# A three-stage Perceiver block on eight cores: round one's softmax, folding and gates in another order, and with them the position remainder, the experts' transposes and the weight loads

## The chip, the cores and the metric

One Trainium2 chip, eight cores. Each core works on one of the eight batch elements with a copy of all weights; the cores do not exchange data. The time is that of the slowest core, in microseconds (us) of device time: 128.86 us, the median of two runs (128.76 and 128.97).

## The reference, cut to what matters

```python
# stage 1: three rounds of slot attention against a context P of 1601 rows (x is 64 tokens of 256)
Pn = rmsnorm(P, input_norm_w);  k = Pn @ Wk.T;  v = Pn @ Wv.T
for _ in range(3):
    q = rmsnorm(slots, slot_norm_w) @ Wq.T
    attn = softmax(einsum('bkd,bmd->bkm', q, k) * D**-0.5, axis=-2)      # over the 64 slots
    attn = attn / (sum(attn, axis=-1) + EPS)                             # over the context
    slots = gru_cell(einsum('bkm,bmd->bkd', attn, v), slots, wih, whh, bih, bhh)
x = x + slots
# stage 2: attention of 16 heads of 64 over the 64 tokens, with contextual positions
G = sigmoid(sim);  Pos = min(reverse_cumsum(G), 63)
E = q @ pos_emb;  w = Pos - floor(Pos)
sim = sim + w * E[ceil(Pos)] + (1 - w) * E[floor(Pos)]
x = x + softmax(sim) @ v @ Wout + b_out
# stage 3: 8 experts (256 -> 2*512 -> 256), the two best of each token, all experts computed
hidden = silu(gate_out) * up_out;  expert_out = hidden @ down_w
x = x + sum(of the two best, weighted)
```

Ahead of each stage stands a layer norm.

## The kernel before

Every engine has its own program, written out by hand, and runs it strictly in that order; semaphores tie them together. Nothing is planned by a scheduler.

**Stage 1.** The context lies in 13 tiles of 128 rows (12 full, a tail of 65), 64 slots beside each. `parts` cuts them in three: tiles 0 to 3, 4 to 7 and 8 to 12; `groups` cuts the third again in three and two tiles. In round one (`s == 0`) TensorE turns the context in pairs of tiles (`turn_context(0)` to `turn_context(6)`, L705), ScalarE and VectorE split it into two float16 halves (L418, L1236), and TensorE computes scores of each part (`scores`, L630). VectorE scales them (`read`, L1114), takes maxima (`peak`, L1120) and makes a bias (`shift_of`, L1127), which needs the inverse row norms `rinv` that GpSimd makes (`row_norms`, L365 and L367, from sums of squares of which some are made by GpSimd, L375, and added by VectorE, `square_sums`, L1241). ScalarE then takes one exponential for each tile (L472). In rounds two and three the second part has another form: GpSimd makes the table `rr` of products (`row_table`, L382), VectorE scales by it (`read_scaled`, L1134) and subtracts the maxima (`shift_down`, L1139), ScalarE takes one exponential over all four tiles (L481), and VectorE adds up (`total`, L1144). For each group VectorE inverts (L1151), weighs (L1156) and multiplies (`attend`, L1161, which sets `a_done`), and TensorE multiplies it with the context (`update`, L789).

In round one only, TensorE also folds Wv into the input weights of the recurrent cell: `fold_values(e)`, L676, two halves of 128 rows, each of 512 and 256 columns in float32; ScalarE and VectorE split the products into float16 halves (L438 and L439; L1274 and L1276). They stand behind `scores(s, 2)` and ahead of `update`. The state's share of the gates (`gate_of_state`, L749 for the biases and L757) is multiplied in float32 in round one; in later rounds it takes three float16 passes of the split weights `whh16` (L630), which ScalarE and VectorE make in round one (L433, L1207), a half of the rows at a time. TensorE's order behind `update` in round one is: gate 0, the transpose of the update (L832), gate 2, the update's share of gates R and N (L630), gate 1, the update's share of gate Z. The new state (`new_state`, L1219 to L1230) follows `z_full`.

**Stage 2.** VectorE turns the positions into shifts (L1330 to L1346) and bit masks (L1322), and moves the table `tab` by a predicated copy for each of five bits and two halves of the heads (`shift_pick`, L1386), with a copy on ScalarE between two bits (`move`, L573). Between the first two bits VectorE makes the fractional rest `fr` of the position (`rest`, L1351, twice). TensorE runs products of zeros (`idle`, L637) meanwhile, and then adds the table entry and the two neighbours to the scores (`into_scores`, L895), the latter once `neighbours` (L1406, L1408) has made them.

**Stage 3.** For each expert TensorE makes the up product (`up`, L970), turns the hidden values (`turn_hidden`, two transposes, L978), and makes the down product (`down`, L987). ScalarE takes the tanh (L614) and copies the turned values out (`take_hidden`, L608); VectorE makes silu and the share (L1461, L1478). In the loop the order is up(e+3), turn(e+1), down(e).

**Loads.** SyncE issues nearly all loads on one queue, in this order: the input, the context, Wv and the cell's weights, the attention's weights, and the experts, 1.5 MB each (`gu` 1024 KB and `dn` 512 KB). Experts 0 to 3 have buffers of their own and wait for nothing. Expert 4 waits for `aw_lo`, expert 5 for `h_ready` of the last round (the end of stage 1), expert 7 for `k_proj`.

## Time and profile before

| what | value |
|---|---|
| median of the runs | 128.86 us |
| the profiled execution, its time | 128.53 us |
| its span on the slowest core (core 1) | 126.7 us |
| spans of the eight cores | 123.9 to 126.7 us; the second slowest, core 4, 126.2 us |
| TensorE busy | 113.4 us, 89% |
| VectorE busy | 73.4 us, 58% |
| ScalarE busy | 56.0 us, 44% |
| GpSimd busy | 20.7 us, 16% |
| moved by DMA | 21.24 MB |

Stage 1 runs to about 67 us (round one to 38, round two to 52), stage 2 to about 98, stage 3 to the end. TensorE's busy time holds 28.5 us of products of zeros (L637), so its share says little of what bounds a stage. The chain of waits is the view that tells which engine is late at each point; its share by engine is PE 52%, issue 25%, DVE 17%, ACT 3%, POOL 1%. Times below are counted from the start of core 1's span.

### The profile page before, as it was taken

Reading aid. Unit: us, or ns where it says so; the run is one execution under the profiler, and the core shown is the slowest. Engines: PE = TensorE matmul, PEld = TensorE weight load, DVE = VectorE, ACT = ScalarE, POOL = GpSimd, SP = SyncE. Lnnn points to the kernel's source line nnn. Section 1 sums busy time; section 2 is a strip of 40 time slices with the busy share of each in tenths; the row PEclk is TensorE's granted clock in tenths of the full one; section 3 lists DMA queues with packets and bytes.
Section 4 is the critical chain, followed back from the end, with each engine's and each line's share of the span. In section 5 each row is a group of like instructions: output and inputs, shape, how many; then the busy total and the mean of one; then the engine's idle time right before and its main releaser. Section 6 shows DMA issues by size and latency. Waiting matters only on the chain.

```text
span 126.7 us, 3237 instructions; the slowest of 8 cores (123.9 to 126.7 us)
## 1 busy us (share of the span) xinstructions
PE 113.4 (89%) x1299; PEld 72.7 (57%) x1299; DVE 73.4 (58%) x256; ACT 56.0 (44%) x177; POOL 20.7 (16%) x31
## 2 busy tenths in 40 slices
PE   6999955999998889896998999949899999999992
PEld 2547845559967776496753593417273324555571
DVE  5277697783573982759556229999724583323310
ACT  4004899865353994359940225260530124222220
POOL 4040166300002109230480000000001000000000
PEclk9999997798899999999999999999999999999999
DMA  2989999999999994000003999997000000000000
GB/s 49 243 232 311 323 363 346 311 319 362 319 325 349 335 308 167 0 5 0 5 0 119 314 291 288 304 367 313 3 0 0 5 0 0 0 0 0 8 0 21
DMA packets 4927, 21.24 MB, mean 168 GB/s; under 512 B 942, under 2 KB 1457, under 8 KB 3505
## 3 DMA queue, kind: packets, MB, share of 16 engines
q1 hardware_dynamic: 4767, 20.78, 50.9%
q10 hardware_dynamic: 146, 0.26, 0.7%
q8 instruction: 10, 0.16, 0.6%
q14 instruction: 4, 0.03, 0.1%
HBM read 20.97 MB, written 0.07 MB: 166 GB/s over the span
## 4 chain that ended last, share of the span: by engine, by line
PE 52%; issue 25%; DVE 17%; ACT 3%; POOL 1%; POOLq 0%; DVEq 0%
PE bank L970 11%; PE bank L637 7%; PE bank L987 6%; PE bank L789 6%; PE bank L630 6%; PE bank L676 5%; PE bank L757 2%; PE bank L978 2%; DVE e L1114 2%; DVE mx L1120 2%; PE bank L658 2%; DVE arena L1236 1%; DVE e L1161 1%; PE bank L719 1%; PE bank L666 1%
## 5 line engine op out<-in xcount | busy, mean ns | idle before, releaser
L637 PE MATMUL bank<-idle 128*128 128x512 f16 x104 | 28.5, 411 | 3.4 <-DVE arena L1386 1.7
L637 PEld LDWEIGHTS bank<-idle 128*128 128x128 f16 x104 | 10.1, 107 | 15.6 <-issue 4.5
L472 ACT ACTIVATE e<-e,shift,rinv 128x64 f32<-128x64 f32 x31 | 13.2, 428 | 1.0 <-DVE shift L1127 1.0
L789 PE MATMUL bank<-arena,e 128*64 128x129 f32 x156 | 10.3, 287 | 2.2 <-DVE e L1161 2.2
L630 PE MATMUL bank<-q,arena 128*128 128x64 f16 x234 | 8.8, 199 | 2.7 <-DVE arena L1236 2.6
L789 PEld LDWEIGHTS bank<-arena,e 128*64 128x64 f32 x156 | 9.0, 142 | 3.3 <-DVE e L1161 3.0
L357 POOL TENSOR_TENSOR aqk<-aqk 128x1024 f16<-128x1024 f32 x4 | 8.4, 2136 | 11.6 <-ACT aqk L464 5.9
L630 PEld LDWEIGHTS bank<-q,arena 128*128 128x128 f16 x234 | 8.0, 102 | 3.5 <-DVE arena L1236 3.1
L614 ACT ACTIVATE arena<-bank 128x256 f32<-128x256 f32 x8 | 3.1, 384 | 15.4 <-PE bank L970 15.4
L1461 DVE SCALAR_TENSOR_TENSOR arena<-arena,bank 128x256 f32<-128x256 f32 x8 | 3.4, 419 | 10.7 <-ACT arena L614 10.7
L350 POOL TENSOR_TENSOR ln_r<-ln_var,minus_half 128x1 f32<-128x1 f32 x3 | 1.7, 554 | 35.2 <-DVE ln_var L1029 35.2
L970 PE MATMUL bank<-gu_early,arena 128*64 128x512 f32 x32 | 7.3, 597 | 0.0
L676 PE MATMUL bank<-arena 128*128 128x512 f32 (+1 forms) x16 | 6.2, 543 | 0.0
L630 PE MATMUL bank<-h,arena 128*128 128x64 f16 x108 | 4.9, 193 | 1.2 <-DVE h L1226 0.9
L472 ACT ACTIVATION_READ_ACCUMULATOR e<-e,shift,rinv 128x1 f32 x31 | 5.8, 187 | 0.0
L630 PEld LDWEIGHTS bank<-h,arena 128*128 128x128 f16 x108 | 4.1, 98 | 2.6 <-DVE h L1226 1.9
L1114 DVE TENSOR_TENSOR e<-bank,rb 128x256 f32<-128x256 f32 (+1 forms) x7 | 3.1, 446 | 3.6 <-ACT rb L452 2.4
L390 POOL TENSOR_TENSOR hr<-hms,minus_half 64x1 f32<-64x1 f32 x3 | 1.6, 545 | 21.6 <-DVE hms L1091 21.6
L1236 DVE TENSOR_TENSOR arena<-bank,arena 128x512 f16<-128x512 f32 (+1 forms) x7 | 4.4, 646 | 1.2 <-ACT arena L418 1.2
L676 PEld LDWEIGHTS bank<-arena 128*128 128x128 f32 x16 | 3.3, 216 | 2.5 <-issue 2.4
L1161 DVE TENSOR_TENSOR e<-e,rw 128x256 f32<-128x256 f32 (+2 forms) x12 | 4.5, 375 | 0.4
L573 ACT ACTIVATE arena<-arena 128x132 f32<-128x132 f32 (+3 forms) x8 | 2.6, 369 | 4.6 <-DVE arena L1386 4.6
(201 smaller groups left out, 219.9 us busy)
## 6 DMA issues: line engine op xcount, KB each, us to landing
gu_early<-in_gu SPq DMA_DIRECT2D x4, 1024.0 KB, 22.5
aqk<-in_aqk SPq DMA_DIRECT2D x1, 2048.0 KB, 18.7
dn_early<-in_dn SPq DMA_DIRECT2D x4, 512.0 KB, 23.1
aqk<-in_gu SPq DMA_DIRECT2D x2, 1024.0 KB, 10.4
arena<-in_gu SPq DMA_DIRECT2D x2, 1024.0 KB, 12.9
arena<-in_ctx_main SPq DMA_DIRECT2D x3, 516.0 KB, 8.1
av<-in_av SPq DMA_DIRECT2D x1, 1024.0 KB, 21.1
wo<-in_wo SPq DMA_DIRECT2D x1, 1024.0 KB, 21.3
```

The source lines that it names most:

```text
L357: pool.tensor_tensor(aqk16[:, w, 1, c], aqk32[:, w, c], aqk16[:, w, 0, c], ALU.subtract).then_inc(aw_lo, 1)
L472: ins = act.activation(e32[:, t], e32[:, t], ACT.Exp, scale=rinv[:, t:t + 1], bias=shift[:, t:t + 1], accum_out=sm[:, t:t + 1])
L630: ins = pe.matmul(out, stat(a, c), mov(b, c), start=(first and i == 0), stop=(last and i == len(todo) - 1))
L637: pe.matmul(bank[:, b, :], idle16[:, 0:P], idle16[:], start=True, stop=True)
L676: last = pe.matmul(out, wv[:, o, e * P:(e + 1) * P], wihT[:, o, g0:g1], start=(o == 0), stop=(o == C - 1))
L789: last = pe.matmul(U[c * N:(c + 1) * N], e32[:, t], X[:, t, c], start=(t == 0), stop=(t == MT - 1))
L970: last = pe.matmul(UP[e % UPS][h * N:(h + 1) * N], x3T[:, c * N:(c + 1) * N], gu_of(e)[:, c, h].rearrange("p g n -> p (g n)"), start=(c == 0),
L987: last = pe.matmul(OUT[c * N:(c + 1) * N], hidT[:, e % 2, j, h * N:(h + 1) * N], dn_of(e)[:, f, c], start=(e == 0 and f == 0), stop=(e == ...
L1114: dve.tensor_tensor(e32[:, t0:t1], SC[k], rb[:].unsqueeze(1).broadcast_to([P, t1 - t0, N]), ALU.mult).then_inc(sc_read, 1)
L1161: dve.tensor_tensor(e32[:, t0:t1], e32[:, t0:t1], bc(rw[:, t0:t1]), ALU.mult).then_inc(a_done, 1)
L1236: dve.tensor_tensor(XT16[:, 1, :, t0 * P:t1 * P], XTP[g], XT16[:, 0, :, t0 * P:t1 * P], ALU.subtract).then_inc(XT_lo, 1)
L1461: dve.scalar_tensor_tensor(sg[:, e % 2], th[:, e % 2], 1.0, UP[e % UPS][:, 0:FH], ALU.add, ALU.mult).then_inc(sg_done, 1)
```

## The change

- **Second group in round one.** It takes the form that rounds two and three have: `row_table(0)` on GpSimd (between the norms of part 1 and the last squares), `read_scaled`, `shift_down` and one wide exponential, then `total`.
- **Fold.** `fold_values(e, part)` now makes one product (512 or 256 columns). The first, (0, 0), stands ahead of `scores(0, 2)`, the other three behind it. ScalarE takes both parts of half 0 between the wide exponential and the last five, VectorE its two parts between the groups, and the parts of half 1 on either side of `take_update`.
- **Gates.** `whh16` is made a gate at a time (512 columns instead of 768), gate 1 first; gate 1 of round one then uses the float16 form. Gate 2's low half, and the attention weights' first scaling, move into round two.
- **Rest.** `rest` is gone from VectorE. ScalarE casts `even` to float32 (in the place of the copy of `v32`, which goes ahead of the moves), and TensorE adds it to the position with two products of 512 columns in bank 1; `neighbours` reads that sum with its signs turned.
- **Turns.** The hidden values are turned in pairs (0, 1), (2, 3), (4, 5), then 6 and 7 alone, behind the down products.
- **Loads.** All experts wait for the end of stage 1.

```diff
             for e in range(E):
-                if e == LATE:
+                if e == 0:
+
+                    sp.wait_ge(h_ready, ITERS + 1)
+                elif e == LATE:
 
                     sp.wait_ge(aw_lo, 2 * C)
-                elif e == LATE + 1:
-
-                    sp.wait_ge(h_ready, ITERS + 1)
...
                     row_norms(1)
+                    row_table(0)
...
-                if s:
-                    exponentials_at_once(s)
-                else:
-                    exponentials(s, 1)
+                exponentials_at_once(s)
+                if s == 0:
+                    high_ih(0, 0)
+                    high_ih(0, 1)
                 exponentials(s, 2)
                 if s == 0:
-                    for c in range(C):
-                        high_ih(c)
-                    high_hh(0)
+                    high_ih(1, 0)
+                    high_ih(1, 1)
+                    high_hh(1)
...
+            act.wait_ge(v_proj, 1)
+            act.activation(v32, VP, ACT.Copy).then_inc(v_taken, 1)
             for g in range(2):
                 move(g, 0)
-            act.wait_ge(v_proj, 1)
-            act.activation(v32, VP, ACT.Copy).then_inc(v_taken, 1)
+
+            act.wait_ge(mask_made, 3)
+            act.activation(fr, even[:, :, 0:N], ACT.Copy).then_inc(even_cast, 1)
...
                     turn_context(6)
+                    fold_values(0, 0).then_inc(ih_full, 1)
                     scores(s, 2)
-                    fold_values(0)
-                    fold_values(1)
+                    pe.wait_ge(sc_read, 1)
+                    fold_values(0, 1).then_inc(ih_full, 1)
+                    fold_values(1, 0).then_inc(ih_full, 1)
+                    fold_values(1, 1).then_inc(ih_full, 1)
...
             idle(3, 22)
-            pe.wait_ge(picked, 7)
-            idle(3, 6)
+
+            pe.wait_ge(even_cast, 1)
+            pe.matmul(REST, ident, pos, start=True, stop=False)
+            pe.matmul(REST, ident, fr, start=False, stop=True).then_inc(rest_made, 1)
+            idle(3, 2)
+            pe.wait_ge(picked, 8)
+            idle(3, 3)
...
             for e in range(E):
                 if e + UPS < E:
                     up(e + UPS)
-                if e + 1 < E:
-                    turn_hidden(e + 1)
                 down(e)
+                if e in (1, 3):
+                    turn_hidden((e + 1) // 2)
+                elif e in (4, 5):
+                    turn_hidden(e - 1)
...
-                    for g in range(len(groups)):
-                        if g == 2:
-                            row_rms(TA, MR)
+                    invert(s, 0)
+                    weigh(s, 0)
+                    attend(s, 0)
+                    shift_of(s, 2)
+                    total(s)
+                    invert(s, 1)
+                    weigh(s, 1)
+                    attend(s, 1)
+                    row_rms(TA, MR)
+                    low_ih(0, 0)
+                    for g in range(2, len(groups)):
                         invert(s, g)
                         weigh(s, g)
                         attend(s, g)
+                        if g == 2:
+                            low_ih(0, 1)
...
-                    read(s, 1)
+                    low_context(6)
+                    row_rms(0, TA)
+                    read_scaled(s)
                     peak(s, 1)
-                    low_context(6)
+                    shift_down(s)
                     square_sums(1, MT - ST)
-                    shift_of(s, 1)
...
-            for g in range(2):
-                shift_pick(0, g)
-            half(0, rest)
-            half(1, rest)
```

TensorE in round one, from the last two transposes of the context to the update; `bank<-q,arena` are scores, `bank<-arena 128x512` and `128x256` the fold. Before:

```order
L705 MATMUL bank<-const,arena 128x128
L630 MATMUL bank<-q,arena 128x64 [waits q_hi,XT_lo]
L630 MATMUL bank<-q,arena 128x64 x19
L630 MATMUL bank<-q,arena 128x64 [waits q_lo]
L630 MATMUL bank<-q,arena 128x64 x9
L676 MATMUL bank<-arena 128x512 [waits rb_ready,sc_read,in_wih,in_wv]
L676 MATMUL bank<-arena 128x512
L676 MATMUL bank<-arena 128x256 x2
L676 MATMUL bank<-arena 128x512 [waits rb_ready,sc_read,in_wih,in_wv]
L676 MATMUL bank<-arena 128x512
L676 MATMUL bank<-arena 128x256 x2
L789 MATMUL bank<-arena,e 64x129 [waits tail_clear,rms_done,a_done]
```

The same place of the changed kernel:

```order
L718 MATMUL bank<-const,arena 128x128
L689 MATMUL bank<-arena 128x512 [waits rb_ready,in_wih,in_wv]
L689 MATMUL bank<-arena 128x512
L644 MATMUL bank<-q,arena 128x64 [waits q_hi,XT_lo]
L644 MATMUL bank<-q,arena 128x64 x19
L644 MATMUL bank<-q,arena 128x64 [waits q_lo]
L644 MATMUL bank<-q,arena 128x64 x9
L689 MATMUL bank<-arena 128x256 [waits in_wih,rb_ready,in_wv,sc_read]
L689 MATMUL bank<-arena 128x256
L689 MATMUL bank<-arena 128x512 [waits rb_ready,in_wih,in_wv]
L689 MATMUL bank<-arena 128x512
L689 MATMUL bank<-arena 128x256 [waits rb_ready,in_wih,in_wv]
```

Two of the eight products of the fold now stand ahead of the 30 products of the last scores, six behind them.

VectorE in round one, from the second part's scores to the first group's weights (`e<-bank,rb` is `read`, `arena<-bank,arena` the context's low half, `ms<-aqk` the sum of squares, `rw` the weights). Before:

```order
L1114 TENSOR_TENSOR e<-bank,rb 128x256 [waits sc_full,rb_ready]
L1120 TENSOR_REDUCE mx<-e 128x4 [waits sc_read]
L1236 TENSOR_TENSOR arena<-bank,arena 128x2x128 [waits XT_hi]
L1241 TENSOR_REDUCE ms<-aqk 128x2 [waits sq_done]
L1127 SCALAR_TENSOR_TENSOR shift<-mx,rinv 128x4 [waits rinv_ready,peaked]
L1103 SCALAR_TENSOR_TENSOR arena<-ms_eps,rinv 128x8 x2
L1114 TENSOR_TENSOR e<-bank,rb 128x320 [waits sc_full,rb_ready]
L1120 TENSOR_REDUCE mx<-e 128x5 [waits sc_read]
L1127 SCALAR_TENSOR_TENSOR shift<-mx,rinv 128x5 [waits rinv_ready,peaked]
```

The same place of the changed kernel:

```order
L1281 TENSOR_TENSOR arena<-bank,arena 128x2x128 [waits XT_hi]
L1131 SCALAR_TENSOR_TENSOR arena<-ms_eps,rinv 128x8 [waits rinv_ready]
L1131 SCALAR_TENSOR_TENSOR arena<-ms_eps,rinv 128x8
L1162 TENSOR_TENSOR e<-bank,rr 128x256 [waits sc_full,rr_done]
L1148 TENSOR_REDUCE mx<-e 128x4 [waits sc_read]
L1167 TENSOR_TENSOR e<-e,mx 128x256 [waits peaked]
L1286 TENSOR_REDUCE ms<-aqk 128x2 [waits sq_done]
L1142 TENSOR_TENSOR e<-bank,rb 128x320 [waits sc_full,rb_ready]
L1148 TENSOR_REDUCE mx<-e 128x5 [waits sc_read]
L1187 RECIPROCAL sm<-sm 128x4 [waits exp_done]
L1192 TENSOR_TENSOR rw<-sm,rinv 128x4 [waits inverted]
L1197 TENSOR_TENSOR e<-e,rw 128x256 [waits weighed]
```

The last low half of the context comes first, the second part's scores wait for the table `rr`, and the sum of squares stands behind `shift_down`.

## Rows read from the trace of the kernel before

**Rows 1.** Chain that ended last, round one: start us, length us, what
```profile
20.53 1.78 PE bank L630 x30
22.31 6.01 PE bank L676 x16
28.32 3.57 PE bank L789 x52
...
35.41 0.89 PE bank L757 x8
```

**Rows 2.** Instructions in order of time, round one: start, us, engine, line, shapes
```profile
14.62 0.86 PE L630 MATMUL bank<-q,arena 128*128 128x64 f16 x24
...
19.56 1.18 POOL L375 TENSOR_TENSOR aqk<-arena 128x256 f32<-128x256 f32 x2
20.77 0.69 DVE L1241 TENSOR_REDUCE ms<-aqk 128x2 f32<-128x512 f32 x1 [0.30 <-POOL aqk L375]
22.20 1.20 POOL L367 TENSOR_TENSOR rinv<-ms_eps,minus_half 128x5 f32<-128x5 f32 x1
24.08 0.44 ACT L472 ACTIVATE e<-e,shift,rinv 128x64 f32<-128x64 f32 x1 [0.59 <-DVE shift L1127]
26.79 0.29 DVE L1161 TENSOR_TENSOR e<-e,rw 128x128 f32<-128x128 f32 x1
27.27 0.75 DVE L1274 SCALAR_TENSOR_TENSOR arena<-bank,iw_ws,arena 128x512 f16<-128x512 f32 x1 [0.19 <-ACT arena L439]
```

**Rows 3.** Core 1 by stretch: length, busy us (PE, PEld, DVE, ACT, POOL), PEclk, DMA, GB/s
```profile
22.00:23.00 1.00, 1.00 (x7) 0.60 (x5) 0.17 (x1) 1.00 (x7) 0.92 (x2) 0.50 0.97 303
31.00:32.00 1.00, 1.00 (x17) 0.79 (x13) 0.06 (x1) 0.00 (x0) 0.00 (x0) 0.81 1.03 369
```

**Rows 4.** Line L676 on core 0: ns min/median/max, first and last start us
```profile
L676 PE MATMUL bank<-arena x16: 379/486/676, 20.2 to 25.3; 128*128 128x512 f32 x8, 128*128 128x256 f32 x8
```

**Rows 5.** Instructions in order of time, round two
```profile
40.67 0.22 ACT L452 ACTIVATE rb<-bank 128x64 f32<-128x64 f32 x1 [1.34 <-PE bank L719]
...
40.97 0.61 POOL L382 TENSOR_TENSOR rr<-rinv,rb 128x256 f32<-128x256 f32 x1 [0.82 <-ACT rb L452]
...
43.12 0.41 DVE L1139 TENSOR_TENSOR e<-e,mx 128x256 f32<-128x256 f32 x1
...
46.03 2.20 PE L789 MATMUL bank<-arena,e 128*64 128x129 f32 x36 [0.16 <-DVE e L1161]
```

**Rows 6.** Instructions in order of time, stage 2
```profile
78.25 4.92 PE L637 MATMUL bank<-idle 128*128 128x512 f16 x22
...
81.50 0.75 DVE L1351 SCALAR_TENSOR_TENSOR arena<-arena 128x256 f32<-128x256 int16 x2
81.86 0.58 ACT L578 ACTIVATE arena<-bank 128x512 f32<-128x512 f32 x1
...
86.20 2.98 PE L895 MATMUL bank<-arena,const 128*128 128x256 f32 x12
...
87.18 1.59 PEld L895 LDWEIGHTS bank<-arena,const 128*128 128x128 f32 x8 [0.36 <-DVE arena L1406]
```

**Rows 7.** Chain that ended last, stage 3: start us, length us, what
```profile
117.62 1.72 PE bank L970 x8
119.33 0.37 PE bank L978 x2
```

**Rows 8.** Instructions in order of time: the context's transposes
```profile
13.69 1.09 PE L705 MATMUL bank<-const,arena 128*128 128x128 f32 x8
...
15.32 0.63 PE L705 MATMUL bank<-const,arena 128*128 128x128 f32 x4
```

**Rows 9.** Core 1 by stretch, columns as in rows 3
```profile
69.00:87.00 18.00, 16.07 (x210) 9.38 (x208) 12.30 (x43) 6.41 (x19) 0.55 (x1) 1.00 1.00 322
```

**Rows 10.** The page, 40 slices of 3.17 us: granted clock in tenths, GB/s moved
```profile
PEclk9999997798899999999999999999999999999999
...
GB/s 49 243 232 311 323 363 346 311 319 362 319 325 349 335 308 167 0 5 0 5 0 119 314 291 288 304 367 313 3 0 0 5 0 0 0 0 0 8 0 21
```

141 lines of the change are left out of this document (80 added, 61 removed).

## The prediction

> **What bounds the kernel now.** I read three views. First the chain of waits, from its end backwards: it is the list of who was late. In round one it lies on TensorE without a break from 20.53 us to the last gates: 30 score products, the fold (6.01 us), the update's 52 passes (3.57 us), the gates, the last of them behind 36.30 us [rows 1]. Second, the instructions in order of time beside it: the last weights that the update needs are ready at 27.08 us (26.79 + 0.29) [rows 2], but TensorE starts on the update at 28.32 only, since the fold stands ahead [rows 1]. So in this round the softmax of ScalarE and VectorE is hidden under a fold that could have been done earlier. Third, the stretches: ahead of 20.53 us TensorE has nothing to do for some 2 us (it waits for the last low half of the context), and after that gap it works at a granted clock of 0.50, half of 2.4 GHz [rows 3]; the page has 0.7 for the two slices from 19 to 25.3 us [rows 10]. On core 0 the same fold runs from 20.2 us to the end of its last product at about 25.6, 5.4 us for it [rows 4]; core 1 pays 0.6 us more there, and 0.7 us more in the scores (1.78 us for 30 products, where 24 took 0.86 us) [rows 1, 2]. In stage 3 TensorE is busy to the end, up, turn, down [rows 7]. In stage 2 the chain goes through VectorE's picks and then TensorE's additions to the scores [rows 6].
>
> **Fold and second group.** I lay the changed order out on core 1's clock; up to 18.5 us nothing moves. TensorE: the first fold product is a third of 5.4 us (1024 of 3072 columns) = 1.8 us, 18.5 to 20.3. Scores of part 3: 30 × 0.036 us = 1.1 us, to 21.4. The other three fold products, 3.6 us, to 25.0. Now the update can start at 25.0 if its weights are there.
>
> VectorE and GpSimd decide that. `rinv` of part 2 is ready at about 19.6, when GpSimd went on to its squares [rows 2]. The table `rr` takes 0.61 us [rows 5], to 20.25. VectorE, which has by then done the last low half, scales and takes maxima, each an operation over 256 columns like `shift_down`'s 0.41 us [rows 5], 0.45 with its handover, and starts `shift_down` itself at 21.17; the sum of squares cannot start before GpSimd's two squares, now 20.25 to 21.45 (1.18 us [rows 2]): 21.5 to 22.2 instead of 20.77 to 21.46. That makes the third `rinv` (an estimated 0.35 for the sum ahead of it, and 1.20 us [rows 2]) ready at 23.75 instead of 23.40. `shift_of` of part 3 was about 0.2 us ahead of the exponential that it released at 24.08 [rows 2], at 23.9; it stays at about 23.8, and ScalarE's last five exponentials start at 24.08 as before [rows 2]. The wide exponential replaces four single ones (4 × 0.43 us) and, with the two copies of fold half 0, lies before 24.08 in time that ScalarE had. So the 0.35 us by which `rinv` is later fits into what it had to spare against the maxima; were that cover gone it would cost up to 0.35.
>
> Behind that VectorE has more than before between the groups: `total` (0.44 us, a reduction of 256 columns) and the two low halves of the fold (the longer 0.75 us, or 0.67 to the next one's start [rows 2], the shorter an estimated 0.4). I get the first group's weights at 23.8, the second's at 25.1, the third's at 26.8 and the last's at 27.75 instead of 27.08. TensorE: 16 passes a group at 0.061 us (36 in 2.20 [rows 5]) = 1.0 us: group one to 26.0, group two to 27.0, group three's 12 passes to 27.75, group four's 8 to 28.3. The update ends at **28.3 instead of 31.89: 3.6 us less**. I take 3.5 for the handovers. The bounds: with TensorE at 0.81 as at 31 us before [rows 3] the last 20 passes cost 0.25 more; a VectorE late by a whole low half (0.67) costs that.
>
> Queued behind `take_update` is the low part of (1, 1), and gate 2 on TensorE waits for it. It needs ScalarE's copy, which follows the exponentials (24.08 + 5 × 0.43 = 26.2, and about 1.1 us for the two copies: 27.3), so it is not late: it is done at about 29.4, while TensorE makes gate 0, and gate 2 follows as before.
>
> **Gates.** Gate 1's eight float32 passes took 0.89 us on the chain [rows 1]; twelve float16 products take 12 × 0.036 = 0.43 us [rows 2]. **0.45 us less.** Its low half must be there: ScalarE makes the high one before the update is turned, VectorE the low one (the same operation over 512 columns took 0.75 us [rows 2]) behind the update's low half, about 0.5 us before TensorE arrives. If it is late, up to 0.75 us comes back. The parts that move into round two fall where both engines wait: VectorE for the norm and `rb`, ScalarE 1.34 us ahead of `rb` [rows 5], into which one scaling of 1024 columns fits (0.58 us for 512 [rows 6], so at most 1.16). Cost nil, at most 0.3 us each. Round one: 3.5 + 0.45 = **4.0 us**.
>
> **Rest.** VectorE issues two operations less, 0.85 us from the first's start to the next instruction (0.75 busy [rows 6] and a handover). But the next pick then waits for ScalarE: its cast takes the place of a copy of 0.58 us [rows 6], and the moves of the next bit start behind it, which I make 0.2 us of lateness. Left: 0.65 us on VectorE. TensorE must be in time too: 22 idle products end at 82.95 (78.25 + 22 × 0.213, by 4.92 us for the group with its drain [rows 6]), the two new float32 products take 2 × 0.9 = 1.8 us (as a 512-column fold product), five idle ones 1.1 us: 85.8, when the first table entry can be added (86.20 before [rows 6]). The two entries end at 86.65; the first neighbours went in at 87.18 [rows 6]. **0.55 us less**, now bound by TensorE. Bounds: 0 if TensorE is 0.5 us late, 0.65 if it is not.
>
> **Turns.** A turn holds the down products back by 0.37 us for two transposes [rows 7]. Eight transposes took 1.09 us and four 0.63 [rows 8], so one adds 0.115 us, and 0.37 - 0.23 = 0.14 us is the turn-round itself. Three turn-rounds of eight fall away: **0.4 us less**. The copy of 512 columns (about 0.6 us) has an up product of 1.72 us [rows 7] to hide under.
>
> **Loads.** 12.6 MB (8 × 1.5 MB) now start when stage 1 ends, at 67.1 - 4.0 = 63.1 us. Before, 6 MB of them did, at 322 GB/s between 69 and 87 us [rows 9]. With 2 us to the first bytes and that rate the last lands at 65 + 39 = 104 us; the last up product began at 117.62 [rows 7], now 112.6. Each earlier expert has more room. Nothing waited for a load behind these in the queue, so their leaving the first 50 us gives nothing that I can price. Cost nil, with 8 us of cover. Rate needed: 12.6 MB in 47.5 us = 265 GB/s.
>
> **Sum.** 4.0 + 0.55 + 0.4 = 5.0 us. The profiled execution took 128.53 us (span 126.7 on core 1), so 123.5; the median of the runs is 0.33 above that execution, so **123.8 us**. The second slowest core's span is 0.5 us shorter and its order the same, so it does not cap the gain.
>
> **The rivals.**
> *The half-clock stretch stays.* Should the slowest core's clock still be 0.50 for some 3.5 us after 20 us, the scores cost 0.7 and the fold 0.6 more, and the update starts later by that: 123.8 + 1.3 = 125.1. For it: core 1's clock is still 0.50 at 22 us, 1.5 us after work came back [rows 3]. Against: the gap that came before it is now filled. 0.14.
> *The whole die is held at 0.81.* Core 1 had this at 31 us [rows 3], and 0.8 in both slices around it [rows 10]. The work now comes denser and earlier: with 0.81 from 20 us on, scores, fold and the first groups (5.7 us) grow by a quarter, 1.3 us, of which 0.5 is slack before the third group: +0.8, 124.6. 0.12. The Trainium skill, "TensorE: Matmul & The Clock Gate", Part 1, says that a current limiter takes a die to 13/16 when three of its cores run dense matmuls; the trace's 0.81 agrees [rows 3], and by that rule filling the gap buys less than it seems.
> *VectorE becomes the bound of round one.* It has 1.5 us more work between 23 and 28 us. If handovers or reads of banks that TensorE writes stretch it by 1 us, 124.9. 0.1.
> *The loads come too late.* This one ends on the other side. The lowest full slice of the trace is 232 GB/s [rows 10]. At that rate the last expert lands at 65 + 54.3 = 119.3, 6.7 us after it is wanted: 130.5, slower than before. The point is 239 GB/s (52.6 us), where the stall eats the 5 us. Against: the slices while late loads ran show 288 to 367. 0.04, and another 0.02 for a stall of a few us.
> *The change does not do what it says*: an uncounted wait leaves round one where it was, only stages 2 and 3 gain: 127.9. 0.03.
>
> **How the numbers follow.** 0.55 for the forecast itself (123.0 to 124.6 by its own bounds), the rest as above. About 2% (126.3 us) is what a measurement of this kernel can tell from no change. Faster by over 2%: the forecast and the first three rivals, 0.91; within 2%: 0.05; slower by over 2% (above 131.4, loads under 230 GB/s): 0.04. The range for 8 in 10 runs from 122.8 to 125.6.
>
> **What would show it.** Right: no gap on TensorE between the last context transposes and the update, a granted clock of 1.00 at 22 us, the update's end 3.5 us earlier, float16 products in gate 1, `shift_of` of part 3 at about 23.8; in stage 2 the neighbours' products 0.55 us nearer to the values' products; in stage 3 five turns, and no wait of an up product for a load. Wrong: TensorE waiting for VectorE in the update by over 1 us, the new `rest` products ending after the last pick, or SyncE's loads landing after 112 us.

## The result, and the profile after

| | before | changed | ratio (95% interval) |
|---|---|---|---|
| median of the runs | 128.63 us (10 runs) | 125.12 us (11 runs) | 0.9736 (0.9704 to 0.9768) |
| the profiled execution, its time | 128.53 us | 124.50 us | |
| its span on the slowest core | 126.7 us (core 1) | 122.7 us (core 5) | |

Faster by 2.6%; the prediction had 3.9% (123.8 us). The measured 125.12 us lies inside the range of 122.8 to 125.6, but outside the forecast's own bounds of 123.0 to 124.6, and close to a rival's 124.9 (VectorE as the bound). The profiled execution took 4.03 us less, where the sum said 5.0.

The page of the changed kernel, the rows that answer to [rows 10]:

```profile
PEclk9999999988888999999999999999999999999999
...
PE 45%; issue 25%; DVE 19%; POOL 6%; ACT 2%; POOLq 1%; DVEq 0%
```

The clock of TensorE no longer drops to 7 around 20 us, but is 8 in five slices from 24.5 to 40 us. GpSimd, 1% of the chain before, has 6% of it now. The chain that ended last shows where, in round one (start us, length us, what; core 5):

```profile
18.51 1.05 POOL rinv L370
19.70 0.62 POOL rr L387
...
22.82 1.21 POOL rinv L370
...
26.80 0.37 DVE e L1197
27.22 1.76 PE bank L804 x20
...
32.60 0.80 PE bank L644 x24
```

Before, this stretch was TensorE alone [rows 1]. Now it is GpSimd and VectorE up to 27.22, and TensorE has only the last 20 of the update's 52 passes left when the third group's weights come (12 for that group, 8 for the last). The last row is gate 1 in its float16 form, 12 products, with the 12 of the update's share of gate Z behind them. Rows beside the chain, in order of time, to be set against the times that the prediction named:

```profile
20.27 1.18 POOL L378 TENSOR_TENSOR aqk<-arena 128x256 f32<-128x256 f32 x2
...
24.12 0.17 DVE L1155 SCALAR_TENSOR_TENSOR shift<-mx,rinv 128x5 f32<-128x5 f32 x1
24.32 0.44 ACT L479 ACTIVATE e<-e,shift,rinv 128x64 f32<-128x64 f32 x1 [1.19 <-DVE shift L1155]
27.86 0.29 DVE L1197 TENSOR_TENSOR e<-e,rw 128x128 f32<-128x128 f32 x1
```

Core 5 by stretch (columns as in [rows 3]) has the clock:

```profile
22.00:23.00 1.00, 1.00 (x3) 0.39 (x3) 0.97 (x3) 1.00 (x3) 0.42 (x2) 1.00 1.07 352
...
28.00:29.00 1.00, 1.00 (x14) 0.58 (x11) 0.82 (x2) 0.00 (x1) 0.00 (x0) 0.81 0.87 317
```

Round two has a row that was not there before. Instructions in order of time, core 5:

```profile
36.41 1.12 POOL L395 TENSOR_TENSOR hr<-hms,minus_half 64x1 f32<-64x1 f32 x1 [12.39 <-DVE hms L1118]
36.45 0.67 DVE L1254 SCALAR_TENSOR_TENSOR arena<-arena 128x512 f16<-128x512 f32 x1
```

L1254 is gate 2's low half, one of the parts moved here. `hr`, the norm's root on a single column, took 1.12 us; in the kernel before it took 0.54 to 0.55 us in each round, and so it does here in rounds one and three. The chain of round two runs through it (`36.41 1.13 POOL hr`).

In stage 2 the products of zeros, the second of the two products of the remainder (L912; L911 is the first), the table's entries and neighbours (L918), and the weights of the first neighbours (in order of time, core 5):

```profile
75.68 4.92 PE L651 MATMUL bank<-idle 128*128 128x512 f16 x22
...
81.30 1.02 PE L912 MATMUL bank<-arena,const 128*128 128x512 f32 x2
...
83.24 2.77 PE L918 MATMUL bank<-arena,const 128*128 128x256 f32 x12
...
84.02 1.59 PEld L918 LDWEIGHTS bank<-arena,const 128*128 128x128 f32 x8 [0.16 <-DVE arena L1447]
```

The first neighbours go in 8.34 us behind the start of the 22 idle products; before it was 87.18 - 78.25 = 8.93 [rows 6]. In stage 3, the chain again: a turn of two experts, the up product behind it, and one of the turns of a single expert:

```profile
101.50 0.59 PE bank L1002 x4
102.09 1.87 PE bank L993 x8
...
118.06 0.37 PE bank L1002 x2
```

To compare the stages I take marks on VectorE: the start of the first sum of squares, and the starts of the results that close a stretch (`h` of L1268 in each round, the last `xn`, `y_out`), all of the slowest core:

| stretch | before, core 1 | changed, core 5 | less | forecast |
|---|---|---|---|---|
| first sum of squares to first new state | 21.85 | 18.63 | 3.22 | 4.0 |
| round two | 14.41 | 15.11 | -0.70 | 0 |
| round three | 14.59 | 14.57 | 0 | 0 |
| stage 2 | 31.18 | 30.59 | 0.59 | 0.55 |
| stage 3 | 26.47 | 25.58 | 0.89 | 0.4 |

3.22 - 0.70 + 0.59 + 0.89 = 4.0 us, the time that the execution gained. So three terms were off, in both directions, and the last of them (stage 3) hid part of the others. "New state" below is always the first row of this table; it is steadier than the whole time, since in every trace here but that of `fold_back` one to three cores begin that first sum of squares some 1.5 us later than the rest (at 15.9 to 16.2 us), and mostly these decide the span.

### The profile page after: what moved, and what is told of

Same layout as the page of the kernel before. It is cut to its first block, busy times and chain, and to the rows that moved or that the text cites. A ratio compares the mean times of both kernels' runs of the same rounds, so it can differ in the third digit from the quotient of the medians.

```text
span 122.7 us, 3248 instructions; the slowest of 8 cores (121.0 to 122.7 us)
## 1 busy us (share of the span) xinstructions
PE 112.8 (92%) x1306; PEld 72.8 (59%) x1306; DVE 73.8 (60%) x256; ACT 54.9 (45%) x169; POOL 21.9 (18%) x32
## 4 chain that ended last, share of the span: by engine, by line
PE 45%; issue 25%; DVE 19%; POOL 6%; ACT 2%; POOLq 1%; DVEq 0%
PE bank L993 12%; PE bank L651 7%; PE bank L1012 6%; PE bank L804 5%; PE bank L644 5%; POOL rinv L370 3%; DVE e L1197 2%; PE bank L1002 2%; PE bank L672 2%; DVE mx L1148 2%; PE bank L772 2%; DVE e L1142 1%; POOL hr L395 1%; PE bank L732 1%; DVE e L1162 1%
## 5 line engine op out<-in xcount | busy, mean ns | idle before, releaser
L479 ACT ACTIVATE e<-e,shift,rinv 128x64 f32<-128x64 f32 x27 | 11.5, 429 | 1.6 <-DVE shift L1155 1.6
L644 PE MATMUL bank<-q,arena 128*128 128x64 f16 x234 | 8.2, 195 | 0.6 <-DVE arena L1281 0.6
L1502 DVE SCALAR_TENSOR_TENSOR arena<-arena,bank 128x256 f32<-128x256 f32 x8 | 3.4, 420 | 9.0 <-ACT arena L628 9.0
L644 PE MATMUL bank<-h,arena 128*128 128x64 f16 x120 | 5.4, 195 | 0.9 <-DVE h L1271 0.5
L644 PEld LDWEIGHTS bank<-h,arena 128*128 128x128 f16 x120 | 4.6, 99 | 2.4 <-DVE h L1271 1.7
L689 PE MATMUL bank<-arena 128*128 128x512 f32 (+1 forms) x16 | 5.7, 503 | 0.0
L395 POOL TENSOR_TENSOR hr<-hms,minus_half 64x1 f32<-64x1 f32 x3 | 2.2, 739 | 17.2 <-DVE hms L1118 17.2
L1012 PEld LDWEIGHTS bank<-dn_early,arena 128*64 128x64 f32 x64 | 3.8, 137 | 2.3 <-issue 2.3
L479 ACT ACTIVATION_READ_ACCUMULATOR e<-e,shift,rinv 128x1 f32 x27 | 5.1, 187 | 0.0
L1519 DVE SCALAR_TENSOR_TENSOR arena<-arena,bank 128x256 f32<-128x256 f32 x8 | 3.8, 481 | 1.6 <-PE bank L1002 1.4
L451 ACT ACTIVATE hsq<-h 128x128 f32<-128x128 f32 x3 | 0.9, 309 | 7.9 <-DVE h L1110 6.0
```

The costliest lines, as they stand in the source:

```text
L479: ins = act.activation(e32[:, t], e32[:, t], ACT.Exp, scale=rinv[:, t:t + 1], bias=shift[:, t:t + 1], accum_out=sm[:, t:t + 1])
L644: ins = pe.matmul(out, stat(a, c), mov(b, c), start=(first and i == 0), stop=(last and i == len(todo) - 1))
L689: last = pe.matmul(FOLD[e][part], wv[:, o, e * P:(e + 1) * P], wihT[:, o, g0:g1], start=(o == 0), stop=(o == C - 1))
L1012: last = pe.matmul(OUT[c * N:(c + 1) * N], hidT[:, e % 4, j, h * N:(h + 1) * N], dn_of(e)[:, f, c], start=(e == 0 and f == 0), stop=(e == ...
L1519: dve.scalar_tensor_tensor(hid[:, k], sg[:, k], share[:, e:e + 1], UP[e % UPS][:, FH:2 * FH], ALU.mult, ALU.mult).then_inc(hid_done, 1)
```

## The experiments

### Round two: the parts that were moved there

**low_late.** The changed kernel; the low halves go elsewhere:

```diff
-                if s == 1:
-                    low_state_weights(2)
...
                     low_state_weights(1)
+                    low_state_weights(0)
                 new_state(s)
                 if s == 0:
-                    low_state_weights(0)
+                    low_state_weights(2)
```

> The changed kernel, but gate 0's low half of the state weights is made behind gate 1's in round one and gate 2's at the end of round one; VectorE has none beside GpSimd's inverse norm in round two. Contention theory (the two-input operation of VectorE stretches GpSimd's power of 64x1 from 0.55 to 1.12 us, and everything behind it waits): that instruction goes back to 0.55 us in round two, round two (first to second new state) from 15.1 to about 14.5 us, time 0.55 to 0.6 us under the changed kernel's. Clock rival (round two is longer because the granted clock is 0.81 for longer): the instruction stays at 1.12 or round two stays above 15.0 us, time unchanged within 0.2 us.

Measured: 123.31 us, ratio 0.9628 (0.9559 to 0.9696). Round two takes 14.40 to 14.43 us on all eight cores, and `hr` never more than 0.55 us:

```profile
34.22 0.54 POOL L395 TENSOR_TENSOR hr<-hms,minus_half 64x1 f32<-64x1 f32 x1 [11.62 <-DVE hms L1118]
```

So the 0.6 us were the neighbour's, and round one stayed at 17.90 to 17.92 us with the low halves at its end. Another loss went with them: the time is 1.28 us under that of `loads_early` on the same chip, where 0.55 to 0.6 was expected. Shortly after the wait of TensorE for `hr`, some cores fall to clock 0.50; here is core 4 of the changed kernel by stretch, whose round two took 15.93 us (TensorE went on at 36.33 us, the clock fell at 37.03):

```profile
37.00:38.00 1.00, 1.00 (x25) 1.00 (x22) 0.85 (x2) 1.00 (x2) 0.61 (x1) 0.51 0.00 0
```

With `low_late` no core has that in round two. Over all traces here, it came on 13 of the 56 cores whose `hr` of round two took 1.12 us and on none of the 56 where it took 0.54. The long `hr` makes it possible, then, and something that the rows don't show decides on which core: `four_exps` and `beside_two` have the long `hr` on all cores and this stretch on none.

**beside_two, beside_one.** Is it that VectorE is busy at all, or what it reads? Both kernels are the one before with one operation behind `low_query` of round two, its result unused. `beside_two` has

```diff
                 low_query(s)
+                if s == 1:
+                    dve.scalar_tensor_tensor(kT[:].rearrange("p t n -> p (t n)").bitcast(F16)[:, 0:2 * D], whhT[:, 0, 0:2 * D],
+                                             WS, whh16[:, 0, 0, 0:2 * D], ALU.mult, ALU.subtract)
```

> The kernel before with one more operation on VectorE in round two, behind the query's low part: 512 columns, two inputs in SBUF (the same as a gate's low half, the result unused). Contention theory: GpSimd's inverse norm beside it goes from 0.55 to about 1.1 us and round two from 14.42 to about 15.0 us. Rival (it is something else in the changed kernel that lengthens it): 0.55 us, and round two within 0.1 us of 14.42.

and `beside_one` in its place

```diff
+                    dve.reduce_sum(kT[:, 0, 0:2], whhT[:, 0, 0:2 * D].rearrange("p (t n) -> p t n", t=2), AX_X)
```

> The kernel before with a VectorE sum over 512 float32 columns with one input in SBUF, put into round two at the place where the run beside_two had an operation of 512 columns with two inputs; its result is not used. There GpSimd's hr took 1.12 us instead of 0.55 and round two 15.00 us instead of 14.41 on every core. Theory (two inputs of VectorE hold up GpSimd at the memory): with one input hr stays at 0.54 to 0.56 us and round two at 14.4 to 14.5. Rival (any VectorE work there holds it up, or VectorE's own queue does): hr at about 1.1 us and round two at 15.0, or hr at 0.55 and round two still 0.5 us longer.

Core 4, in order of time. With two inputs in SBUF:

```profile
37.47 1.13 POOL L390 TENSOR_TENSOR hr<-hms,minus_half 64x1 f32<-64x1 f32 x1 [15.38 <-DVE hms L1091]
37.51 0.68 DVE L1257 SCALAR_TENSOR_TENSOR kT<-arena 128x512 f16<-128x512 f32 x1
```

With one:

```profile
37.48 0.54 POOL L390 TENSOR_TENSOR hr<-hms,minus_half 64x1 f32<-64x1 f32 x1 [15.39 <-DVE hms L1091]
37.52 0.67 DVE L1257 TENSOR_REDUCE kT<-arena 128x2 f32<-128x512 f32 x1
```

Same place, same length on VectorE, 0.04 us behind GpSimd in both. Two inputs cost `hr` 0.59 us and round two 0.59 us (14.99 to 15.00 us on all cores); one input costs neither (14.41 to 14.43). The times of the two runs, one execution each, fit: 128.48 and 127.86 us beside 127.84 and 127.9 of before.

The two operations differ in their output too, 512 columns against two. A row of round one rules that out as the cause: there VectorE writes 512 columns as well, with one input in SBUF and the other in PSUM (a `bank`), and `hr` beside it keeps its 0.55 us. Core 4 of `beside_two`, in order of time:

```profile
11.32 1.29 DVE L1236 TENSOR_TENSOR arena<-bank,arena 128x512 f16<-128x512 f32 x2
11.40 0.55 POOL L390 TENSOR_TENSOR hr<-hms,minus_half 64x1 f32<-64x1 f32 x1 [0.77 <-DVE hms L1091]
```

The Trainium skill has this in "SBUF — State Buffer", Who interferes with whom: a VectorE instruction with two SBUF inputs contends with a GpSimd instruction that reads SBUF, a reduction does not. Both runs agree. The Trainium skill also says in the same page, under "SBUF: two separate sides", that whichever of the two starts first keeps the interface for its whole instruction. The rows don't show that: GpSimd's instruction starts 0.04 us earlier and is the one that is held up, while VectorE's keeps its 0.68 us. And an overlap need not cost anything. In core 1 of `after_again` GpSimd's third `rinv` runs from 21.34 to 22.54 us at its usual 1.20, and a VectorE product with two SBUF inputs falls inside it at its usual 0.42:

```profile
22.08 0.42 DVE L1197 TENSOR_TENSOR e<-e,rw 128x256 f32<-128x256 f32 x1
```

Two SBUF inputs beside GpSimd are a risk, then, whose price has to be read from the rows of the very place.

### Round one: what gave the gain, and what cost

**four_exps.** The changed kernel with the second group in its old form (`read`, `shift_of`, four exponentials; no table `rr`, no `total`, in round one), the context's last low half still first:

```diff
-                    row_table(0)
...
-                exponentials_at_once(s)
+                if s:
+                    exponentials_at_once(s)
+                else:
+                    exponentials(s, 1)
...
-                    read_scaled(s)
+                    read(s, 1)
                     peak(s, 1)
-                    shift_down(s)
+                    shift_of(s, 1)
```

> The changed kernel with the second group of round one as before (four exponentials with bias, no table rr, no total, no shift_down); all else as changed. Theory (the new form lengthens VectorE's and GpSimd's chain, which now ends the round: rr 0.6, total 0.4, the third inverse norm 0.3 us later): the time is 0.3 to 0.8 us under the changed kernel's. Rival (ScalarE needs the time that the wide exponential frees, for the fold's copies: four take 1.7 us instead of 0.4): 0.3 to 1.3 us over it.

Measured: 123.11 us, ratio 0.9629 (0.9606 to 0.9653). The new state comes at 17.20 to 17.23 us on six cores, against 17.90 on all of them in the run `after_again` of the changed kernel below: the wide exponential costs 0.70 us. (The time gained more than the 0.3 to 0.8 us expected, 1.48 against `loads_early` on the same chip; there three cores had the stretch at clock 0.50 in round two and here none.) GpSimd shows the start of it. In order of time, core 1 of each (their first sums of squares start at 14.29 and 14.42 us). `four_exps`:

```profile
17.90 1.19 POOL L378 TENSOR_TENSOR aqk<-arena 128x256 f32<-128x256 f32 x2
...
20.68 1.20 POOL L370 TENSOR_TENSOR rinv<-ms_eps,minus_half 128x5 f32<-128x5 f32 x1
```

`after_again`:

```profile
18.22 0.61 POOL L387 TENSOR_TENSOR rr<-rinv,rb 128x256 f32<-128x256 f32 x1
18.79 1.18 POOL L378 TENSOR_TENSOR aqk<-arena 128x256 f32<-128x256 f32 x2
...
21.34 1.20 POOL L370 TENSOR_TENSOR rinv<-ms_eps,minus_half 128x5 f32<-128x5 f32 x1
```

The table `rr` stands ahead of GpSimd's squares, VectorE sums these later, and the third `rinv`, which the last five exponentials need, is ready at 22.54 instead of 21.88, counted from the first sum of squares 0.53 us later. The last group's weights come 0.71 us later (12.26 instead of 11.55 us behind it); the difference of the two, 0.18, I did not trace.

On the other two cores of `four_exps` the new state comes at 17.37 and 17.73. These are cores where the first fold product, now ahead of the scores, waits for the cell's weights: on core 6 they landed at 17.55 us and the product began at 17.64. The profiled execution of the changed kernel has it on core 6, where they landed at 18.02 and the new state came at 19.23 instead of 18.63:

```profile
18.11 1.96 PE L689 MATMUL bank<-arena 128*128 128x512 f32 x4 [1.33 <-issue]
```

In the order of before such a late load had the scores ahead of it to hide under. The prediction did not name this wait. It fell on cores that begin the round early, so it did not set the time.

**fold_back.** The changed kernel with the first fold product behind the last scores:

```diff
-                    fold_values(0, 0).then_inc(ih_full, 1)
                     scores(s, 2)
+                    fold_values(0, 0).then_inc(ih_full, 1)
                     pe.wait_ge(sc_read, 1)
```

> The changed kernel with the first fold product behind the last scores, so that TensorE has its gap of 2 us ahead of them again. Forecast's theory (the gap costs the clock): granted clock 0.50 for some us after the gap, scores 1.8 us instead of 1.1, fold slower, update later by 1.7 + 1.3 us less the 0.4 us that VectorE leaves: 1.5 to 2.5 us over the changed kernel. Rival (only the order mattered, as VectorE ends the round): under 0.8 us over it.

Measured: 124.86 us, ratio 0.9757 (0.970 to 0.9813). The new state comes at 18.05 us on seven cores, 0.15 later than in the changed kernel. On the eighth, core 4, it comes at 19.67: there the half clock came back behind the gap. So the theory's 1.5 us and more holds for one core in eight and not for the rest; in the changed kernel VectorE, not the fold's place, ends the round.

That is so only because of the wide exponential. The update of core 0 of `fold_back` (first sum of squares at 15.01 us), and below it of core 0 of `four_exps` (at 15.90), in order of time:

```profile
25.04 3.09 PE L804 MATMUL bank<-arena,e 128*64 128x129 f32 x52
```

```profile
24.49 3.67 PE L804 MATMUL bank<-arena,e 128*64 128x129 f32 x52
```

With the fold behind the scores the update starts at 10.03 us and its 52 passes run without a wait, to 13.12. With the first piece ahead it starts at 8.59, and without the wide exponential it ends at 12.26. So by estimate from these two rows the fold's new place would be worth some 0.86 us in a kernel without the wide exponential, of which that exponential leaves 0.15. No run has the fold back and the four exponentials together.

**wide_only.** The kernel before with the wide form of the second group alone (and what feeds it):

```diff
                     row_norms(1)
+                    row_table(0)
...
-                if s:
-                    exponentials_at_once(s)
-                else:
-                    exponentials(s, 1)
+                exponentials_at_once(s)
...
-                    read(s, 1)
-                    peak(s, 1)
                     low_context(6)
+                    row_rms(0, TA)
+                    read_scaled(s)
+                    peak(s, 1)
+                    shift_down(s)
                     square_sums(1, MT - ST)
-                    shift_of(s, 1)
```

> The kernel before, with the second group of round one alone in the new form (table rr, one wide exponential, total); fold, gates, rest, turns and loads as before. Theory (before, the fold on TensorE hides this chain): the update starts and the round ends where they did, time within 0.4 us of before, ratio 0.997 to 1.003. Rival (the longer chain shows here too): 0.4 us or more above before; a gain, by nobody expected, would be below 0.997.

Measured: 126.92 us, ratio 0.9914 (0.9885 to 0.9942): a gain of 0.9%, small but clear of 1, which neither theory had. The new state comes at 19.17 to 19.19 us on five cores, where round one of the kernel before has 20.9 to 21.1 on most (21 of the 24 cores of `beside_one`, `beside_two` and `turns_only`, which share it). (Two more cores, at 20.24 and 20.26, have a stretch at clock 0.50.) By `four_exps` the wide form costs something, so another of its edits had to give about 2.5 us. The one for which TensorE waits is the order of steps on VectorE: `low_context(6)` now stands ahead of the read of the second group.

**context_first.** The kernel before with that alone:

```diff
+                    low_context(6)
                     read(s, 1)
                     peak(s, 1)
-                    low_context(6)
                     square_sums(1, MT - ST)
```

> The kernel before with one step moved: on VectorE the low half of the last piece of context (128x256) goes ahead of the read of the second group's scores, as the changed kernel has it; the exponentials, the folded weights and all else as before. It is to tell why the form with one wide exponential, put into the kernel before by itself, made it 0.9% faster (0.9914) where 'no change' was expected. Theory (clock): TensorE waits for that half, and the wait brings the stretch at clock 0.50 from 20 to 22 us that every core of before shows; with the half first TensorE goes on and stays at 1.0. Then the first new state comes 18.3 to 19.3 us behind the first sum of squares, where before has 20.9 to 21.0 on most cores, so 1.6 to 2.6 us fall away on these; the ratio by the slowest core is 0.980 to 0.993, below that of the wide form alone. Rival (form): the wide exponential itself gave the gain and the step moved nothing: the new state stays at 20.9 to 21.0, ratio 0.997 to 1.003.

Measured: 125.55 us, ratio 0.982 (0.9776 to 0.9864). The new state comes at 18.58 to 18.59 us on seven cores: 2.4 us less from moving one operation of 0.41 us by two places. Core 4 of the kernel before (first sum of squares at 16.23 us), in order of time:

```profile
19.57 0.41 DVE L1114 TENSOR_TENSOR e<-bank,rb 128x256 f32<-128x256 f32 x1
20.35 0.41 DVE L1236 TENSOR_TENSOR arena<-bank,arena 128x256 f16<-128x256 f32 x1
...
20.83 1.75 PE L630 MATMUL bank<-q,arena 128*128 128x64 f16 x30 [2.06 <-DVE arena L1236]
```

and by stretch:

```profile
21.00:22.00 1.00, 1.00 (x23) 1.00 (x21) 0.92 (x4) 1.00 (x6) 0.04 (x1) 0.50 1.07 377
```

Core 4 of `context_first` (first sum of squares at 16.01 us):

```profile
19.81 1.05 PE L630 MATMUL bank<-q,arena 128*128 128x64 f16 x30 [1.26 <-DVE arena L1236]
```

```profile
21.00:22.00 1.00, 1.00 (x3) 0.38 (x2) 1.00 (x5) 1.00 (x6) 0.05 (x1) 1.00 1.00 344
```

The wait ahead of the scores is 1.26 us instead of 2.06, the scores start 0.8 us earlier after the first sum of squares (3.80 instead of 4.60), and the clock stays at 1.00, so that the 30 score products take 1.05 us instead of 1.75, and the fold behind them starts at full clock. On core 6 the stretch at 0.50 came all the same, and its new state at 20.22. That splits the 2.4 us: 0.8 are the shorter wait, and 1.6 the clock (20.22 - 18.59, at the same wait). The expectation says that every core of before shows the stretch at 0.50; core 0 of the profiled execution does not, and its new state came at 20.49.

Against this run, `wide_only` at 19.18 pays 0.60 us for the wide form. It pays them in another place than the changed kernel: the update ends at 13.11 to 13.12 us in both, but in `wide_only` VectorE is still at the fold's low halves until 14.05 and takes the update only then.

**gate_f32.** The changed kernel with gate 1 of round one in float32 again:

```diff
-                    if gate == 1:
-                        pe.wait_ge(hh_lo, 1)
...
-                    if s == 0 and gate != 1:
+                    if s == 0:
```

> The changed kernel with the first gate of round one multiplied in float32 again, as before the change, instead of from the two float16 halves; the halves are still made. The gate's matmuls took 1.36 us in float32 and 0.93 us in float16 in the two chains. Theory (the gate is on the chain): the first new state comes 0.43 us later, at 18.3 to 18.4 us behind the first sum of squares where the changed kernel has 17.90; ratio to before 0.974 to 0.979 where the changed kernel has 0.9716 to 0.9736. Rival (ScalarE or the halves end it): no more than 0.1 us, 0.970 to 0.975.

Measured: 124.32 us, ratio 0.9749 (0.9693 to 0.9805), too wide to tell 0.4 us. The mark does: 18.43 to 18.45 us instead of 17.90, with the update's end where it was (12.97). The gate is on the chain, for 0.54 us.

### Stage 3 and the loads

**turns_only.** The kernel before with the turns of the changed one and nothing else:

```diff
-                if e + 1 < E:
-                    turn_hidden(e + 1)
                 down(e)
+                if e in (1, 3):
+                    turn_hidden((e + 1) // 2)
+                elif e in (4, 5):
+                    turn_hidden(e - 1)
```

> The kernel before with the new order of the last stage alone: experts 0 to 5 are turned in pairs, behind the down products, into a tile of four. Theory (a turn costs TensorE a turn-round of some 0.15 us on either side, paid 3 times less, and the copies are hidden): the last stage, from the normalised rows to the output, takes 25.5 to 25.7 us where before has 26.47 and the changed kernel 25.58; 0.9 us of 127.9, ratio 0.991 to 0.995, and rounds one to three and stage 2 as before. Rival (the gain in that stage needs the later loads or the clock state that the earlier stages leave): the stage stays at 26.2 to 26.5, ratio 0.997 to 1.001.

Measured: 126.94 us, ratio 0.9929 (0.9909 to 0.9949); stage 3 took 25.57 to 25.58 us on all cores (26.47 before), the other stages as before. Two experts in the chain of core 4:

```profile
108.51 0.59 PE bank L983 x4
109.10 1.87 PE bank L974 x8
110.97 0.87 PE bank L993 x16
111.84 1.72 PE bank L974 x8
113.56 0.87 PE bank L993 x16
```

That is 5.92 us. The kernel before, the same view of its core 4, one expert:

```profile
112.61 0.37 PE bank L978 x2
112.98 1.02 PE bank L987 x16
114.00 1.72 PE bank L970 x8
```

3.11 us, so 6.22 for two. The product right behind a turn takes 0.15 us more, whichever it is: down 1.02 instead of 0.87, up 1.87 instead of 1.72. The other half of the 0.30 is the turn itself, 0.59 for four transposes where two times 0.37 are 0.74.

**loads_early.** The changed kernel with the loads of the experts as before:

```diff
-                if e == 0:
-
-                    sp.wait_ge(h_ready, ITERS + 1)
-                elif e == LATE:
+                if e == LATE:
 
                     sp.wait_ge(aw_lo, 2 * C)
+                elif e == LATE + 1:
+
+                    sp.wait_ge(h_ready, ITERS + 1)
```

> The changed kernel with the expert loads as before (experts 0 to 3 at once). Forecast's theory (the loads are hidden either way): time within 0.3 us of the changed kernel, granted clocks alike. Rival (the loads in stages 2 and 3, or their absence from the first 50 us, change the clock or the memory's answers): over 0.5 us to one side, with rounds one to three shorter or longer or stage 3 changed from 25.6 us.

Measured: 124.59 us, ratio 0.9745 (0.9717 to 0.9772), as the changed kernel. New state 17.88 to 17.91, stage 3 25.57 to 25.58. The loads give and take nothing.

### The changed kernel again, and a better one

**after_again** is the changed kernel, beside **best**, which has the edits of `four_exps` and of `low_late`.

> The changed kernel once more, on the chip and in the rounds of the others here, so that they can be compared with it. Its time should be 0.970 to 0.977 of before; round two 15.0 us or more on every core, GpSimd's inverse norm there 1.12 us.

> The changed kernel with both repairs: the second group of round one as before (four exponentials with bias), and no low half of the state weights beside GpSimd's inverse norm in round two. If the two act apart, the times add up: new state one at +17.2 us from the first sum of squares, round two 14.4 us, in all 1.3 us or 1.0% under the changed kernel, 0.955 to 0.962 of before. Rival (they share a cause or another engine ends the round): less than 0.8 us.

Measured: `after_again` 124.6 us, ratio 0.9716 (0.9677 to 0.9756); `best` 122.54 us, ratio 0.9604 (0.9555 to 0.9654). The two repairs add up (new state 17.18 to 17.21 us on six cores, round two 14.41 to 14.42 on all), and `best` is 2.1 us faster than the changed kernel. The marks account for 1.3 of these, as expected; in this trace no core has the stretch at clock 0.50 in round two, and the slowest core of `after_again` (core 6, round two 15.79 us) had it.

## Why the prediction was right or wrong

**The sum** was 1.0 us too large, in three terms that partly cancel.

**"The parts that move into round two ... Cost nil, at most 0.3 us each" failed.** I looked for time in which VectorE and ScalarE wait, and found it. I did not ask who works while they wait: it is GpSimd, on `hr`, and TensorE waits for it. The operation put beside it has two inputs in SBUF and costs 0.59 us (`beside_two` against `beside_one`); where the half clock follows as well, round two takes up to 1.6 us more in all (15.98 us on core 0 of `after_again`). It was 0.70 on the slowest core of the profiled execution, whose clock was 0.81 in part of the round.

**Round one: the size was 0.8 us off, and what bought it was misread.** The view of before was right, TensorE late and at half clock after a gap. But the sum gave 3.5 us to the fold's new place and order, and took the low half of the context as done in time without pricing its move. On most cores, from the usual 21.0 us of before to 17.90:

| part | new state, us | from |
|---|---|---|
| last low half of the context first | -2.4 | `context_first` |
| gate 1 in float16 | -0.54 (forecast 0.45) | `gate_f32` |
| fold in four pieces, the first ahead of the scores, its halves between the groups | -0.85 | `four_exps` (17.20) against `context_first` (18.59), less the gate |
| wide exponential, on top of that | +0.70 | `four_exps` |

The first row has the clock in it, as the forecast case ("the gap that came before it is now filled") had; yet it came without a fold product in the gap: the shorter gap was enough on seven cores of eight. What the product in the gap adds is that it leaves no gap at all on most cores; `fold_back`, without it, had the half clock on one core of eight. The third row is a difference of runs, and its parts were not tried one by one; with the wide exponential in place only 0.15 us of it showed (`fold_back`).

**The cover that wasn't there.** "So the 0.35 us by which `rinv` is later fits into what it had to spare against the maxima." The third `rinv` is later by 0.66, not 0.35 (ready at 24.03 on core 5, before at 23.40, with the first sum of squares at 15.90 and 15.93), of which the table makes 0.53 (`four_exps` against `after_again`), and with the context first the maxima are early: `shift_of` waited for `rinv` until 24.12 (forecast 23.8), and everything behind it followed. The last group's weights came at 28.15 (27.75), and the update's last 20 passes took 1.76 us where 20 x 0.061 is 1.22, at a clock of 0.81 and with the last group's weights to wait for. So the update ended at 28.98 instead of 28.3.

**The rivals.** *The whole die held at 0.81* happened in the profiled execution, from 24.5 to 40 us, and not in `after_again`, whose cores show 0.99 to 1.00 over the span. The update ended nearly alike in both (13.08 and 12.97 us after the first sum of squares), but what follows it took longer: 18.63 against 17.90 for the new state, 0.7 us. I had 0.8, and had put it into the scores and the fold. That the clock is the whole of these 0.7 us is argued from these two executions, not shown. *VectorE becomes the bound* is true, with GpSimd ahead of it, and is why the fold's place moved so little. *The half-clock stretch stays*: gone in round one on every core, back in round two on some, where I had not looked. *Loads too late*: no. Core 5 by stretch:

```profile
105.00:106.00 1.00, 1.00 (x8) 0.34 (x6) 0.36 (x1) 0.00 (x0) 0.00 (x0) 1.00 0.53 213
106.00:107.00 1.00, 1.00 (x16) 0.71 (x14) 0.00 (x0) 0.38 (x1) 0.00 (x0) 1.00 0.04 16
```

They end at about 106 us (forecast 104), 8 us ahead of the last up product (113.93), and the page has 0.0 us of idle time ahead of the up products of the first four experts (the two groups of the other four, 16 products each, have 0.0 too):

```profile
L993 PE MATMUL bank<-gu_early,arena 128*64 128x512 f32 x32 | 7.3, 597 | 0.0
```

**Rest**: 0.59 for 0.55, but not "now bound by TensorE". TensorE kept its time: the table's first entry goes in 7.56 us behind the start of the idle products, forecast 7.55. The first neighbours' weights then wait 0.16 us for VectorE's `neighbours` (`[0.16 <-DVE arena L1447]`, 0.36 before). So VectorE still ends this wait, and its term was 0.60 instead of 0.65 (L1447 starts 7.86 us behind that mark, L1406 started 8.46 behind it before). The number was near, the engine named for it was the wrong one. The path through the picks was also not in the chain of waits, as the prediction has it: there stage 2 of the kernel before is a single piece, "issue", of 27.36 us, and the path stands in the rows in order of time alone. **Turns**: the mechanism was right, the size was not. I took the turn-round from the transposes' own excess, 0.14 us, and overlooked that the product behind pays as well (1.02 where 0.87 is the plain one, in every expert of the chain). So 0.30 us a turn, 0.89 for three, instead of 0.4.

## What to carry to other kernels

Before you move a step into an engine's idle time, look at what the other engines do in that time and whether their instructions share the memory's interfaces with it: here a 0.67 us operation with two SBUF inputs beside a one-column GpSimd operation cost 0.59 us on every core, and at the end of round one it cost nothing. When TensorE waits for a small piece of another engine's queue, put that piece first before anything else is rearranged, and measure it alone: here it gave 2.35 us (`context_first`), more than half of what the changed kernel gained. A bundle of edits hides a loser: a wide exponential that cost 0.7 us passed for part of a gain of 3 us, and the price of a switch between two kinds of product is to be read on both sides of it.

## What the runs showed of the hardware that was not expected

- GpSimd's `hr` (64 x 1) took 1.12 to 1.13 us instead of 0.54 beside a VectorE operation of 128 x 512 with two SBUF inputs, and 0.54 beside one of the same length with one. GpSimd's `rinv` (128 x 5) kept its 1.20 us beside a VectorE operation with two SBUF inputs that fell into its second half.
- The product behind a row of transposes takes 0.15 us more (1.02 for 0.87, 1.87 for 1.72), whether it is a down or an up product.
- A gap of 2.06 us on TensorE was followed by a clock of 0.50 on core 4 of before, one of 1.26 us was not in the same core of `context_first`; after 1.27 us on core 4 of `fold_back` it was:

```profile
17.89 1.75 PE L644 MATMUL bank<-q,arena 128*128 128x64 f16 x30 [1.27 <-DVE arena L1281]
```

Over the traces with such a gap, the half clock followed on all 31 cores with 2.04 to 2.22 us and on 4 of 24 with 1.26 to 1.27 us (`context_first`, `fold_back`, `wide_only`). The longest one did not bring it, on core 0 of the kernel before:

```profile
19.34 1.05 PE L630 MATMUL bank<-q,arena 128*128 128x64 f16 x30 [2.35 <-DVE arena L1236]
```

So the length of the gap alone does not decide it, and a gain bought by a shorter gap comes on most cores, not on all.
